# Layer 0: the loads of x issued by GpSimd behind the sum that frees their buffer, the stores of the maximum map issued by ScalarE

**Profiler page.** How to read it: one execution, slowest core, us unless ns; L and a number is a source line. 1 busy time by engine, 2 the same in 40 slices (tenths; PEclk the granted TensorE clock), 3 DMA queues, 4 the chain that set the end, 5 groups by cost and what they waited for, 6 DMA issues and landing times. The chain is left out here.

```text
span 7712.0 us, 192111 instructions
## 1 busy us (share of the span) xinstructions
PE 5393.3 (70%) x72024; PEld 2075.4 (27%) x72024; DVE 6474.9 (84%) x6987; ACT 2752.4 (36%) x3334; POOL 2639.0 (34%) x1812
## 2 busy tenths in 40 slices
PE   0002776777776776767676676678888888888888
PEld 0001222222222222222222222223333333333333
DVE  9997777777777677777777777689999999999999
ACT  0001544545444454444444444422222222222222
POOL 0001444444444444444444444422222222222222
PEclk9999888878887887888878887889999999999999
DMA  9994666666666666666666666599888888888886
GB/s 412 422 428 191 224 225 228 228 227 225 225 227 220 213 231 219 221 219 230 216 222 227 217 217 221 204 323 324 304 313 306 309 310 287 308 311 304 313 306 228
DMA packets 557866, 2040.83 MB, mean 265 GB/s; under 512 B 159424, under 2 KB 159808, under 8 KB 426096
## 3 DMA queue, kind: packets, MB, share of 16 engines
q1 hardware_dynamic: 474736, 1762.42, 64.6%
q0 software_dynamic: 82432, 268.70, 9.0%
HBM read 1208.47 MB, written 822.28 MB: 263 GB/s over the span
## 5 line engine op out<-in xcount | busy, mean ns | idle before, releaser
L602 PE MATMUL banks<-win,wa 32*32 32x512 f32 x32768 | 2613.9, 729 | 1188.5 <-DMA win<-maps 1157.2
L418 POOL TENSOR_TENSOR fs<-fs,xs 128x2048 f32<-128x2048 f32 x256 | 1162.1, 4539 | 2004.6 <-DVE ups_rows L550 2001.1
L566 DVE TENSOR_REDUCE pool_max<-xs 128x256 f32<-128x1024 f32 x512 | 600.4, 1214 | 1005.3 <-DMA xs<-in_x 1005.0
L612 PE MATMUL banks<-xs,w_mix_now 32*32 32x512 f32 x8192 | 1342.8, 718 | 95.4 <-DVE gated L575 62.6
L789 ACT ACTIVATE yt<-banks,st 128x512 f32<-128x512 f32 x1024 | 649.0, 685 | 1983.9 <-PE banks L827 1873.3
L602 PEld LDWEIGHTS banks<-win,wa 32*32 32x32 f32 x32768 | 896.9, 115 | 1578.9 <-issue 1533.5
L765 POOL DMA_DIRECT2D out_y<-yt x1024 | 604.3, 593 | 2048.1 <-ACT yt L789 2013.3
L439 ACT ACTIVATE banks<-banks,vecs 128x1024 f32<-128x1024 f32 x512 | 557.2, 1088 | 2079.9 <-PE banks L602 2079.9
L612 PE MATMUL banks<-gated,w_mix_now 32*32 32x512 f32 x8192 | 1233.3, 663 | 0.0
L425 POOL TENSOR_TENSOR pair_sum<-xs 128x1024 f32<-128x1024 f32 x256 | 602.2, 2352 | 982.5 <-DMA xs<-in_x 981.0
L550 DVE TENSOR_TENSOR ups_rows<-fs,ups_rows 128x512 f32<-128x512 f32 x1024 | 705.7, 689 | 31.4 <-POOL fs L418 5.1
(11 more groups left out here) (84 smaller groups left out, 5527.4 us busy)
## 6 DMA issues: line engine op xcount, KB each, us to landing
xa<-in_x SPq DMA_DIRECT2D x128, 2048.0 KB, 24.4
xs<-in_x SPq DMA_DIRECT2D x256, 1024.0 KB, 6.2
x<-fs SPq DMA_DIRECT2D x256, 1024.0 KB, 4.0
ups<-ups_rows SPq DMA_DIRECT2D x256, 1024.0 KB, 6.4
xt<-x SPq DMA_DIRECT2D x256, 1024.0 KB, 8.2
up<-ups SPq DMA_DIRECT2D x128, 2048.0 KB, 11.7
out_y<-yt POOLq DMA_DIRECT2D x1024, 256.0 KB, 9.0
win<-maps SPq DMA_DIRECT2D x2048, 64.0 KB, 3.2
```

The lines of the kernel that those rows point to most:

```text
L418: pool.tensor_tensor(fs[:, v, :], fs[:, v, :], xs[:, v, :], ALU.add).then_inc(x1s, 1)
L602: last = pe.matmul(banks[lanes(a), 4 + 2 * e + g, :], wa[lanes(r), h, e, :], win[lanes(r), (u - ATTEND) % 2, place, SHIFTS * h:SHIFTS * h ...
L612: last = pe.matmul(banks[lanes(a), 2 * e + g, :], w_now[lanes(a), i, :], src[lanes(a), W * (2 * g + e):W * (2 * g + e + 1)], start=(i == 0 ...
```

**Old kernel.**

- median of 3 runs: 7781.2 us (7776.27 to 7785.44)
- profiled execution, its own time: 7713.69 us
- its span: 7712.0 us
- busy: DVE, PE, ACT, POOL: 84%, 70%, 36%, 34%
- chain that ended last: issue 21%, DVE 13%, of layer 1 only
- granted TensorE clock, mean of the span: 0.892

**Task.**

```python
def _L0_conv_ref(x, mlp_w, mlp_b, conv_w, conv_b, convout_w, convout_b):
    B, C, H, W = x.shape
    xb = x.reshape(B, C, H // 2, 2, W // 2, 2)
    m = jnp.max(xb, axis=(3, 5))
    a = jnp.mean(xb, axis=(3, 5))
    gate = jax.nn.sigmoid((m + a) * mlp_w[0, 0] + 2.0 * mlp_b[0])
    product = (xb * gate[:, :, :, None, :, None]).reshape(B, C, H, W)
    cat = jnp.concatenate([product, x], axis=1)
    out = lax.conv_general_dilated(cat, conv_w, (1, 1), 'SAME', dimension_numbers=DN) + conv_b[None, :, None, None]
    fs = out
    cm = jnp.max(out, axis=1, keepdims=True)
    ca = jnp.mean(out, axis=1, keepdims=True)
    att = lax.conv_general_dilated(jnp.concatenate([cm, ca], axis=1), convout_w, (1, 1), 'SAME', dimension_numbers=DN)
    att = att + convout_b[None, :, None, None]          # the 7x7 convolution of the two maps
    return jax.nn.sigmoid(att) * fs
...
# layer 1: running maxima of the input in four directions, a 1x1 convolution of the five
x = x + _L0_conv_ref(_gn(x), ...)
x = x + _L1_conv_ref(_gn(x), ...)
```

**Modification.** The load of x of a tile leaves SyncE. GpSimd issues it in its own program, at the start of a step, right behind its sum of the step before, which freed the buffer; its two pooling sums act on the same tile between the same two sums of x as before, and are only written as lag 1 now. The four stores of the maximum map leave SyncE too: ScalarE issues them at the end of its step, behind the gate's sigmoid; SyncE keeps the four of the mean map. All waits on data stay.

```diff
@@ -342,13 +342,6 @@
 
                     def body(img, j, u):
 
-                        if got := stage(img, j, u, POOLED):
-                            at, t, n = got
-                            wait(sp, x1s, n - UNROLL + 1)
-                            passed(sp, passed_sp)
-                            sp.dma_start(xs[:, u, :].rearrange("p (r w) -> p r w", w=W),
-                                         x_rows[bass.ds(P * at, P), bass.ds(first_row(t), ROWS)]).then_inc(x_loaded[u], 16)
-
                         if got := stage(img, j, u, WINDOW):
                             at, t, n = got
                             k = (u - WINDOW) % 2
@@ -388,13 +381,6 @@
                             for r in range(ROWS):
                                 sp.dma_start(maps[images, bass.ds(HALO + first_row(t) + r, 1), 1].rearrange("a r w -> (a r) w"),
                                              mean_rows[LANES * r:LANES * r + SET, k, :]).then_inc(maps_stored[k], 16)
-                            sp.wait_ge(maxes_out, n + 1)
-                            passed(sp, passed_sp)
-                            for r in range(ROWS):
-                                sp.dma_start(maps[images, bass.ds(HALO + first_row(t) + r, 1), 0].rearrange(
-                                    "a r (k w) -> (r k) a w", w=LANES),
-                                    max_rows[WB * r:WB * (r + 1), k, :].rearrange("p (a w) -> p a w", w=LANES)
-                                    ).then_inc(maps_stored[k], 16)
 
                     steps(sp, body)
                     for v in range(UNROLL):
@@ -408,25 +394,32 @@
                 def _(pool):
                     def body(img, j, u):
 
-                        if got := stage(img, j, u, ADDED):
+                        if got := stage(img, j, u, POOLED):
+                            at, t, n = got
+                            wait(pool, x1s, n - UNROLL + 1)
+                            pool.dma_start(xs[:, u, :].rearrange("p (r w) -> p r w", w=W),
+                                           x_rows[bass.ds(P * at, P), bass.ds(first_row(t), ROWS)]).then_inc(x_loaded[u], 16)
+
+                        if got := stage(img, j, u, POOLED + 1):
                             _, _, n = got
-                            v = slot(u, ADDED)
-                            pool.wait_ge(products_a, n + 1)
-                            pool.wait_ge(products_b, n + 1)
-
-                            wait(pool, up_rows, ROWS * n)
-                            pool.tensor_tensor(fs[:, v, :], fs[:, v, :], xs[:, v, :], ALU.add).then_inc(x1s, 1)
-
-                        if got := stage(img, j, u, POOLED):
-                            _, _, n = got
-                            rows = grw(xs[:, u, :])
-                            pool.wait_ge(x_loaded[u], 16 * (img * NJ + j + 1))
+                            v = slot(u, POOLED + 1)
+                            rows = grw(xs[:, v, :])
+                            pool.wait_ge(x_loaded[v], 16 * (uses(img, j, u - POOLED - 1, UNROLL) + 1))
                             wait(pool, pool_sums, n)
                             pool.tensor_tensor(pair_sum[:, :, :], rows[:, :, 0], rows[:, :, 1], ALU.add).then_inc(x_pair_sums, 1)
                             pool.wait_ge(x_pair_sums, n + 1)
                             wait(pool, gate_ins, n)
                             pairs = pair_sum[:, :, :].rearrange("p g (w d) -> p g w d", d=2)
                             pool.tensor_tensor(pool_sum[:, :, :], pairs[:, :, :, 0], pairs[:, :, :, 1], ALU.add).then_inc(pool_sums, 1)
+
+                        if got := stage(img, j, u, ADDED):
+                            _, _, n = got
+                            v = slot(u, ADDED)
+                            pool.wait_ge(products_a, n + 1)
+                            pool.wait_ge(products_b, n + 1)
+
+                            wait(pool, up_rows, ROWS * n)
+                            pool.tensor_tensor(fs[:, v, :], fs[:, v, :], xs[:, v, :], ALU.add).then_inc(x1s, 1)
 
                     steps(pool, body)
 
@@ -489,6 +482,18 @@
                                            gate_in.rearrange("p g w -> p (g w)").unsqueeze(2).broadcast_to([P, W, 2]), ACT.Sigmoid,
                                            scale=gate_scale[:, bass.ds(at, 1)],
                                            bias=gate_bias[:, bass.ds(at, 1)]).then_inc(gates, 1)
+
+                        if got := stage(img, j, u, MAPPED):
+                            at, t, n = got
+                            k = (u - MAPPED) % 2
+                            images = bass.ds(SET * at, SET)
+                            act.wait_ge(maxes_out, n + 1)
+                            passed(act, passed_act)
+                            for r in range(ROWS):
+                                act.dma_start(maps[images, bass.ds(HALO + first_row(t) + r, 1), 0].rearrange(
+                                    "a r (k w) -> (r k) a w", w=LANES),
+                                    max_rows[WB * r:WB * (r + 1), k, :].rearrange("p (a w) -> p a w", w=LANES)
+                                    ).then_inc(maps_stored[k], 16)
 
                     steps(act, body)
 
```

More of the change, by code:

```diff
@@ L409, in body @@
                     def body(img, j, u):
+                        if got := stage(img, j, u, POOLED):
[8 more added lines that the diff above has]
+                            pool.wait_ge(x_loaded[v], 16 * (uses(img, j, u - POOLED - 1, UNROLL) + 1))
+                            wait(pool, pool_sums, n)
+                            pool.tensor_tensor(pair_sum[:, :, :], rows[:, :, 0], rows[:, :, 1], ALU.add).then_inc(x_pair_sums, 1)
+                            pool.wait_ge(x_pair_sums, n + 1)
+                            wait(pool, gate_ins, n)
+                            pairs = pair_sum[:, :, :].rearrange("p g (w d) -> p g w d", d=2)
+                            pool.tensor_tensor(pool_sum[:, :, :], pairs[:, :, :, 0], pairs[:, :, :, 1], ALU.add).then_inc(pool_sums, 1)
                         if got := stage(img, j, u, ADDED):
```

**Outcome.** Faster: a run takes 0.68% less time than it did.

The changed kernel took 7721.5 us (7719.34 to 7745.59, 5 runs) against 7781.2 us of the kernel before (7776.27 to 7785.97, 5 runs): a ratio of 0.9932, 95% interval 0.9916 to 0.9949, so 0.7% faster where 7% had been forecast. The profiled executions show none of even that: 7713.69 us before, 7734.85 us after, so the traces can explain why the gain is small, but not those 0.7%.

A forecast was written before the change was run, and what follows sets the result against it. SyncE's queue was taken to bound layer 0's 256 steps; 16.8 less some 14.7 us saves 2.1 us a step, 540 us in all, so 7781 falls to about 7240 us, range 6970 to 7520.

The forecast's parts named there:

- SyncE's queue as the bound: Layer 0: SyncE's queue, nearly filled by issues, sets the step of about 16.8 us, and the other engines wait for it.
- 4.7 us that could leave the queue: SyncE's queue in layer 0: maximum stores 3.63 us, x's load 0.38 us and their gaps, of 16.7 us a step.
- The windows must then wait for the mean stores to land, about 1.5 us: SyncE in layer 0: some saved time comes back, about 1.5 us, as window loads wait for the mean stores' landing.
- SyncE loop of 13.5 us: SyncE's loop in a layer 0 step after the change, with the wait for the mean stores' landing included.
- GpSimd's load fits, so x lands earlier than today: GpSimd has 7.9 us of work a step; one more issue, perhaps 592 ns, fits behind the sum freeing the buffer.
- ScalarE pays 2 to 2.5 us a step: ScalarE's four issues add about 3.7 us to 8.2, delaying VectorE's product; 2 to 2.5 us onto VectorE's 12.6 a step.
- forecast of 14.7 us a step: Layer 0 step after the change, taken from 14.6 to 15.1 us: VectorE's 12.6 us plus ScalarE's delay.
- Shorter gaps may raise TensorE's clock: TensorE in layer 0 is granted 0.81 of its clock against 1.00 in layer 1; a possible bonus.

**Why the prediction was wrong.**

**The main cause.** The change moved two things off SyncE, and one gave back what the other gained. With the four maximum stores alone on ScalarE the kernel took 7212.0 us, 6.5% less than before (ratio 0.9347). With x's load alone on GpSimd it took 7818.9 us, 1.5% more (1.0149). Together they came to 0.9932. The loss lies in where x's load falls in the step: right behind GpSimd's sum, 3.5 us (median) before SyncE's two stores of 1 MB, so it is still in flight at the first of them in 82% of the steps, against 3% in the kernel before, counted from issue and landing times. The second large store then lands in 9.1 us instead of 6.4. The mean stores stand behind both in SyncE's queue, the next step's window loads wait for the mean stores, and SyncE's wait for map stores rose from 0.5 us to 3.8 us a step (134.4 us before, 964.7 us in 222 waits after).

**That it is the place, not GpSimd's queue,** two kernels show. With x still issued by GpSimd, but only once the second large store had landed, it took 7309.6 us (0.9471). With x issued by ScalarE on a hardware queue near the old place it took 7760.3 us (1.0061), the second large store landing in 8.4 us.

**SyncE's queue as the bound, right.** The prediction held that SyncE's queue set the step of 16.8 us. With the maximum stores alone gone the step fell from 16.85 to 14.88 us, 1.97 us times 256 = 504 us, which is the measured gain of 500 us. Its 4.7 us that could leave the queue was too large: it was read from one step, whose maximum stores took 3.63 us, where the mean between 1000 and 4400 us was 2.6 us, and about 4.1 us with x and the gaps.

**"The windows must then wait for the mean stores to land, about 1.5 us", mis-sized, and the step that failed.** That figure came from the kernel before, where x was issued behind the map stores and was seldom in flight beside the large stores. With it the prediction had a SyncE loop of 13.5 us: about 11.4 us of issues and the gaps between them (16.7 less the 4.7 and less the last gap of 0.6), and 2.1 us from the last store's issue to the first window load, that gap of 0.6 and the 1.5 us. In the changed kernel, counted from its issues between 1000 and 4400 us, the first part took 12.0 us and the second 5.0 us, together the 17 us of the step. So 2.9 of the 3.5 us that were missing lie in this second part, which holds 3.9 us a step of waiting for the mean stores' landing (776.9 us over 200 steps). The first part came out near by luck: the maximum stores saved less than was thought, and the window loads and the large stores took longer than in the step that was read. With x left on SyncE and the maximum stores moved, the wait for the mean stores was 285.4 us, 1.1 us a step, so the 1.5 us would have held there.

**"GpSimd's load fits, so x lands earlier than today", right and no gain.** The issue took 0.55 us, and VectorE's wait for x fell from 1001 to 66 us. But that wait was not what set the step: what sets when windows can load does, and TensorE's wait for them stayed (1157 us before, 1255 us after). The early load only took its turn on the 16 DMA engines from stores that others waited for. The prediction looked at the engines and at one queue's issues, and never asked what x's 1 MB would run in front of.

The Trainium skill has the rule that would have raised the question: by "DMA: Bandwidth & Descriptors", section "Issuing engines are not separate DMA queues", DMAs of whichever engine run on the same 16 DMA engines and interleave. The trace agrees that they are shared; it shows less interleaving than the word suggests, as in the step looked at x's 128 packets had the engines nearly to themselves for 4 us, while SyncE's large stores, issued at 3023.31 us and standing behind the last window load, did not start until 3028. The same page, section "Queues, rings and completion order", says that an engine drains a whole packet of some 9 to 17 descriptors from one ring before it switches; x's 128 records over 16 engines are 8 on each, by an estimate from that section one turn. That would fit a load that is not broken up, but the traces here do not tell the 16 engines apart, so it is not shown.

**"ScalarE pays 2 to 2.5 us a step", wrong, hidden by a right total.** The forecast of 14.7 us a step is near the 14.88 us measured with the maximum stores alone, but not by that road. There VectorE waited for the sigmoid 152.1 us in all, 0.6 us a step, and 1.7 us a step for x (434.8 us), which the sum had not had. ScalarE's four issues took 2.3 us a step, not 3.7. The changed kernel's 983 us of waiting for the sigmoid look like ScalarE's price; taking all issues off ScalarE, with the mean stores ahead of the large ones in both kernels, made it slower, 7380.7 us against 7325.5 us, with VectorE's wait at 704 us against 582. ScalarE was late because TensorE was, and TensorE because the windows were.

**"Shorter gaps may raise TensorE's clock", not in the changed kernel.** Between 1000 and 4400 us the granted clock was 0.81 before and after. With the maximum stores alone moved it was 0.86; how much of the 500 us comes from that was not separated.

**The order in SyncE's queue** is the other way out: the changed kernel with its mean stores ahead of the large stores took 7325.5 us (0.9494), though x still slowed the large stores to 9.0 us. Then mainly the maximum stores on ScalarE were waited for, 681.2 us in 96 waits, and the mean stores for 237.2 us.

**Open.** The 0.7% by which the changed kernel beat the one before is not explained. Their profiled executions lie the other way round, 7713.69 and 7734.85 us, and the kernel before took 7712.2 and 7716.5 us on the chips of the experiments, on which the changed kernel itself was not run; so its 0.9932 is to be compared with their ratios only to within about 1%. With x's load alone moved, the second large store landed in 6.7 us, hardly later than before (6.4 us), and still the kernel lost 1.5%: the wait for map stores rose to 369.9 us, and the issues of the large stores from 0.9 to 1.4 us a step, but why is open. So is why the maximum stores on ScalarE land late once the mean stores come first. What keeps the kernel with x issued late 98 us above the one with x on SyncE was not tested either; x still reaches into the next step's stores there (the second lands in 7.3 us).

**What to carry to other kernels.**

When issues are taken off a full DMA queue, ask next what the waits behind it count on: a small store that others wait for lands only when the large ones ahead of it have, so put it ahead of them. Before a load is moved to be earlier, see what runs on the DMA engines at its new place; early is worth nothing if nobody on the bounding chain waits for it, and here it cost 2 us a step. And try the halves of a change apart: one gave 6.5%, the other took nearly all of it.

**What the runs showed of the hardware.**

- A 1 MB load on one queue can hold back what another queue has issued, in one step nearly altogether for 4 us: the first packet of a large store started 1.8 us after its issue in the median and 4.4 us at the 90th percentile in the changed kernel, against 0.9 us and 0.9 us before, counted from the DMA records between 1000 and 4400 us.
- The loss did not go when the load came by ScalarE's hardware queue (ratio 1.0061) instead of GpSimd's software queue (0.9932). Whether the 1.3% between them is the queue's, that of ScalarE's one more issue or the chips' is not shown.
- The issues of the four mean stores, 8 KB each, took SyncE 3.9 us a step behind the large stores in the kernel before and 1.8 us ahead of them in the kernel with the mean stores first (between 1000 and 4400 us). In one step of the latter:

```profile
3033.36 1.70 SPq L373 DMA_DIRECT2D maps<-mean_rows  x4
3035.59 0.36 SPq L382 DMA_DIRECT2D x<-fs  x1
```
